# Filters in quadrants of TensorE, sixteen product groups in the delta core, other bank splits and a bias moved

## What was changed

Four parts.

1. Filters: only the lower 64 partitions of each band are loaded, half as wide, so a quarter of the bytes; VectorE copies them to the upper 64. Each 128x128 pair becomes four 64x64 products in the quadrants of TensorE (the band of 64 taps leaves the rest zero), in two phases with a wait on TensorE itself between them. There are four sets of bands instead of two, and most loops are written out.
2. Delta core: the two products by the identity go, 18 groups become 16. The identity is now kept inside N[0] and N[2], and masks are applied by copy_predicated. VectorE makes one more masked tile (`first_turned`), GpSimd one more sum (`T2`), ScalarE one copy less. Loops of GpSimd, ScalarE and VectorE are written out.
3. Rotary attention: 3 + 3 banks instead of 4 + 2, and VectorE reduces one head at a time. The causal layer stays as it was.
4. Mixture: the second bias lies beside the expert's weights and is added by VectorE as it reads the result; the product with ones and the copy of the bias go.

```diff
-MAX_RING, EXP_RING = 4, 2
+        MAX_RING, EXP_RING = (4, 2) if causal else (3, 3)
+        HEADS_AT_ONCE = 2 if causal else 1
...
-                        dve.wait_ge(max_scores, m + 2)
-                        nc.vector.reduce_max(M[:, j % 2, col:col + 9:8],
-                                             max_bank[:, m % MAX_RING:m % MAX_RING + 2, 0:W[t]], AX.X)\
-                            .then_inc(max_done, 1)
+                        for g in range(0, 2, HEADS_AT_ONCE):
+                            m, col = max_head(b, u, g), 4 * (u % 2) + t + 8 * g
+                            dve.wait_ge(max_scores, m + HEADS_AT_ONCE)
+                            nc.vector.reduce_max(M[:, j % 2, col:col + 8 * HEADS_AT_ONCE - 7:8],
+                                                 max_bank[:, m % MAX_RING:m % MAX_RING + HEADS_AT_ONCE, 0:W[t]],
+                                                 AX.X).then_inc(max_done, 1)
...
-                nc.tensor.matmul(down_bank[:, n2, 0:C], ones_row[:, :], own_b2[:, n4, :], start=False, stop=True)\
-                  .then_inc(down_done, 1)
...
-                v.tensor_copy(own_b2[:, n4, :], tile_of(b2, e)).then_inc(own_ready, 1)
...
-                    v.tensor_copy(result[:, n, :], down_bank[:, n % 2, 0:C]).then_inc(result_ready, 1)
+                    v.tensor_tensor(result[:, n, :], down_bank[:, n % 2, 0:C], own[:, n, B2_AT:], ALU.add)\
+                     .then_inc(result_ready, 1)
...
-                    src = bass.AP(tensor=rows.tensor, offset=g * (CH_GROUP * FILTER_PAD),
-                                  ap=[[1, P], [FILTER_PAD, CH_GROUP], [1, REACH]])
-                    sp.dma_start(band[:, 2 * n + j, :, :], src).then_inc(loaded[2 * n + j], 16)
+                    src = bass.AP(tensor=rows.tensor, offset=g * (CH_GROUP * FILTER_PAD) + BLOCK,
+                                  ap=[[1, BLOCK], [FILTER_PAD, CH_GROUP], [1, P]])
+                    for part in (LOW,):
+                        sp.dma_start(band[part, n, j, :, :], src).then_inc(loaded[n][j], 16)
...
-                        nc.tensor.matmul(o, band[:, m, c, 0:P], tiles[:, :, 1:], start=True, stop=False)
-                        last = nc.tensor.matmul(o, band[:, m, c, P:REACH], tiles[:, :, 0:TPS],
-                                                start=False, stop=True)
+                        if phase == j:
+                            nc.tensor.matmul(o[TOP], own[LOW], tiles[LOW, :, 1:], start=fresh, stop=True,
+                                             skip_group_check=True)
+                            last = nc.tensor.matmul(o[LOW], earlier[LOW], tiles[LOW, :, 0:TPS], start=fresh, stop=True,
+                                                    skip_group_check=True)
+                        else:
+                            nc.tensor.matmul(o[LOW], own[TOP], tiles[TOP, :, 1:], start=fresh, stop=True,
+                                             skip_group_check=True)
+                            last = nc.tensor.matmul(o[TOP], earlier[TOP], tiles[TOP, :, 1:], start=fresh, stop=True,
+                                                    skip_group_check=True)
...
+                phase_of(g, n, 0).then_inc(begun, 1)
+                pe.wait_ge(begun, g + 1)
+                pe.sem_inc(waited, 1)
+                phase_of(g, n, 1).then_inc(products, 2)
...
+                    nc.vector.tensor_copy(band[TOP, n, j, :, :], band[LOW, n, j, :, :]).then_inc(doubled, 1)
...
-                products(T_early, U2, eye, True).then_inc(T2_done, 1)
...
-                products(T_late, U[1], eye, True)
...
-                products(T_late, N[2], T_[1], False).then_inc(T_done[2], 1)
+                products(T_late, N[2], T_[1], True).then_inc(T_done[2], 1)
...
-                masked(N[2], late_bank, 3, N_kept[2])
+                choose(N[2], late_bank, 3, N_kept[2])
...
                 masked(first, gram_bank, FIRST, first_ready)
+                dve.wait_ge(T2_ready, r + 1)
+                masked(first_turned, gram_bank, TURNED, turned_ready)
                 turn(V, flat(kqvB[:, V_ROW, :, :]), V_ready)
                 dve.wait_ge(T_done[1], now)
                 turn(U[1], flat(T_early), U_kept[1])
```

More of the change, by code:

```diff
@@ L487, in max_free @@
                     pe.wait_ge(qk_in[to][u // (SLOTS // 2)], loads_before(b, to))
-                if g == 0:
-                    wait_positive(pe, max_done, max_head(b, u, g) // 2 - 1)
+                if g % HEADS_AT_ONCE == 0:
+                    wait_positive(pe, max_done, (max_head(b, u, g) + HEADS_AT_ONCE - MAX_RING) // HEADS_AT_ONCE)
             def max_product(b, u, g):
@@ L715 @@
 B1_AT = 2 * FF
+B2_AT = B1_AT + FC
 ROW = C + 1
@@ L751, in mixture @@
         rowsT = s.sb("rowsT", [P, 2, P])
-        own = s.sb("own", [P, 4, B1_AT + FC])
-        own_b2 = s.sb("own_b2", [1, 4, C])
+        own = s.sb("own", [P, 4, B2_AT + C])
         hidden = s.sb("hidden", [P, 2, FC, P])
@@ L786, in mixture @@
         LOADED = 16 * (3 + E)
-        MADE = 12
+        MADE = 11
         block = s.block()
@@ L808, in _ @@
                              io["w2"][e].rearrange("(q p) c -> p q c", p=P)).then_inc(loaded, 16)
-            sp.dma_start(experts[:, :, B1_AT:], io["b1"]).then_inc(loaded, 16)
-            sp.dma_start(b2[:, :, :], io["b2"].unsqueeze(0)).then_inc(loaded, 16)
+            sp.dma_start(experts[:, :, B1_AT:B2_AT], io["b1"]).then_inc(loaded, 16)
+            sp.dma_start(experts[:, :, B2_AT:], io["b2"].partition_broadcast(P)).then_inc(loaded, 16)
             for n in range(2):
@@ L936, in down @@
                 for f in range(FC):
-                    nc.tensor.matmul(down_bank[:, n2, 0:C], hidden[:, n2, f, :],
-                                     own[:, n4, FF + f * C:FF + (f + 1) * C], start=(f == 0), stop=False)
-                nc.tensor.matmul(down_bank[:, n2, 0:C], ones_row[:, :], own_b2[:, n4, :], start=False, stop=True)\
-                  .then_inc(down_done, 1)
+                    last = nc.tensor.matmul(down_bank[:, n2, 0:C], hidden[:, n2, f, :],
+                                            own[:, n4, FF + f * C:FF + (f + 1) * C], start=(f == 0),
+                                            stop=(f == FC - 1))
+                last.then_inc(down_done, 1)
             pe.wait_ge(places_kept, 1)
@@ L1120, in results @@
                     dve.wait_ge(down_done, k + 1)
+                    dve.wait_ge(result_ready, k + 1)
                     fetch(k + 2, (n + 2) % 4)
@@ L2170, in long_filters @@
     HALF = B * (TPS + 1) // 2
+    BLOCK = P // 2
+    SETS = 4
+    LOW, TOP = slice(0, BLOCK), slice(BLOCK, P)
     with Stage(nc, tag) as s:
-        band = s.sb("band", [P, 4, CH_GROUP, REACH])
+        band = s.sb("band", [P, SETS, 2, CH_GROUP, P])
         flip = s.sb("flip", [P, P])
@@ L2176, in long_filters @@
         flip_bank = s.ps("flip_bank", [P, 2, 2, T])
-        loaded = [s.sem(f"loaded{n}") for n in range(4)]
-        made, step, products = s.sem("flip_made"), s.sem("flip_step"), s.sem("products")
+        loaded = [[s.sem(f"loaded{n}_{j}_") for j in range(2)] for n in range(SETS)]
+        made, step, products, begun = s.sem("flip_made"), s.sem("flip_step"), s.sem("products"), s.sem("begun")
         flip_done, flip_kept = s.sem("flip_done"), s.sem("flip_kept_1")
+        waited = s.sem("waited")
+        doubled = s.sem("bands_doubled")
         kept = [s.sem("kept_short_2"), s.sem("kept_long_2")]
@@ L2186, in _, with load @@
         def _(sp):
-            def load(g, n):
+            def load(g):
+                n = g % SETS
                 for j, name in enumerate(("short", "long")):
                     rows = io[name]
-                    src = bass.AP(tensor=rows.tensor, offset=g * (CH_GROUP * FILTER_PAD),
-                                  ap=[[1, P], [FILTER_PAD, CH_GROUP], [1, REACH]])
-                    sp.dma_start(band[:, 2 * n + j, :, :], src).then_inc(loaded[2 * n + j], 16)
[L2194 to L2200, removed]
+                    src = bass.AP(tensor=rows.tensor, offset=g * (CH_GROUP * FILTER_PAD) + BLOCK,
+                                  ap=[[1, BLOCK], [FILTER_PAD, CH_GROUP], [1, P]])
+                    for part in (LOW,):
+                        sp.dma_start(band[part, n, j, :, :], src).then_inc(loaded[n][j], 16)
+            for g in range(groups):
+                if g >= SETS:
+                    sp.wait_ge(products, 2 * (g - SETS + 1))
+                load(g)
         @block.gpsimd
@@ L2207, in _ @@
                                     base=1 - P, pattern=[[1, P]], channel_multiplier=1).then_inc(made, 1)
[L2209 to L2215, removed]
         @block.tensor
@@ L2226, in turn, with phase_of, body @@
                 last.then_inc(flip_done, 1)
-            def body(i, g, n, ahead):
+            def phase_of(g, n, phase):
+                for c in range(CH_GROUP):
+                    for j in range(2):
+                        o = bank[:, 2 * (n % 2) + j, c * NT:(c + 1) * NT]
```

(133 more changed lines are left out.)

16 lines of the change are left out of this document (7 added, 9 removed).

## The computation

```python
# attention, 16 heads of 8 (layer 0 causal, layer 4 rotary and not causal)
attn = softmax(q @ k.T * scale) ; out = attn @ v
# mixture: each token goes to one of 8 experts
h = gelu(x @ W1[e] + b1[e]) ; y = h @ W2[e] + b2[e]
# delta rule, chunks of 32, 4 heads, per chunk
A = strict_lower(k_beta @ k.T) ; attn_inv = solve_triangular(I + A, I)
u = attn_inv @ v ; w = attn_inv @ k_beta
u_t = u - w @ S ; o = q @ S + tril(q @ k.T) @ u_t ; S = S + k.T @ u_t
# two causal filters per channel over the sequence, 5 and 64 taps
f_short, f_long = causal_conv(v, fir_short), causal_conv(v, fir_long)
```

## Where the time went without the edit

| what | value |
|---|---|
| median time | 5189.65 us |
| span of the profiled execution | 5186.7 us |
| PE (TensorE) busy | 4124.2 us, 80% |
| PEld (weight loads) busy | 2471.7 us, 48% |
| DVE (VectorE) busy | 3058.5 us, 59% |
| ACT (ScalarE) busy | 2390.9 us, 46% |
| POOL (GpSimd) busy | 1881.8 us, 36% |
| DMA packets | 269087, 218.32 MB |

### Its profile

One profiled execution on the slowest core, in us unless ns is written; L12 is line 12 of the kernel. 1 busy time (PEld: TensorE's weight loads), 2 busy tenths in 40 slices (PEclk: granted clock), 3 DMA queues, 4 the chain that ended last, 5 costly groups with the idle time before them and its releaser, 6 DMA issues. The chain is left out here.

```text
span 5186.7 us, 175536 instructions
## 1 busy us (share of the span) xinstructions
PE 4124.2 (80%) x73116; PEld 2471.7 (48%) x73118; DVE 3058.5 (59%) x6492; ACT 2390.9 (46%) x5497; POOL 1881.8 (36%) x2784
## 2 busy tenths in 40 slices
PE   4888888629399999995492999999768799995655
PEld 1333333429255555564480333333246789893224
DVE  5555554334466666664346777777486555505887
ACT  1555555215255555541250777777545333313443
POOL 3343433055355555551653222322012233303442
PEclk8888887569699999996795999999788799987777
DMA  2111110511100000002122111111002211071001
GB/s 75 48 46 47 47 47 26 72 47 53 51 2 2 2 2 2 2 2 39 53 58 63 43 47 43 45 47 44 3 8 80 78 41 40 19 224 54 24 20 34
DMA packets 269087, 218.32 MB, mean 42 GB/s; under 512 B 81635, under 2 KB 237220, under 8 KB 268710
## 3 DMA queue, kind: packets, MB, share of 16 engines
q1 hardware_dynamic: 260006, 195.30, 13.7%
q0 software_dynamic: 8704, 17.91, 1.0%
HBM read 139.32 MB, written 73.28 MB: 41 GB/s over the span
## 5 line engine op out<-in xcount | busy, mean ns | idle before, releaser
L687 DVE TENSOR_REDUCE l_M<-l_max_bank 128x2 f32<-128x1024 f32 (+3 forms) x1024 | 1034.0, 1025 | 612.8 <-PE l_max_bank L501 375.0
L647 ACT ACTIVATE l_probs<-l_exp_bank 128x512 f32<-128x512 f32 (+3 forms) x2048 | 954.3, 521 | 629.5 <-PE l_exp_bank L517 620.1
L517 PE MATMUL l_exp_bank<-l_QS,l_KS 49*128 49x512 bf16 (+3 forms) x2048 | 664.7, 366 | 83.3 <-ACT l_probs L647 69.4
L495 PE MATMUL l_max_bank<-l_KS,l_QS 48*128 48x512 bf16 (+3 forms) x2048 | 607.1, 371 | 72.3 <-DMA l_KS<-l_parts_dram 45.9
L479 PE MATMUL l_out_bank<-l_probs,l_V 128*32 128x256 f32 (+2 forms) x6144 | 559.9, 446 | 23.6 <-ACT l_heads_out L603 21.5
L397 POOL TENSOR_SCALAR_AFFINE_SELECT l_probs<-l_probs 128x256 f32<-128x256 f32 x512 | 208.3, 407 | 536.9 <-ACT l_probs L647 534.5
L517 PEld LDWEIGHTS l_exp_bank<-l_QS,l_KS 49*128 49x128 bf16 x2048 | 176.0, 95 | 374.0 <-ACT l_probs L647 351.3
L495 PEld LDWEIGHTS l_max_bank<-l_KS,l_QS 48*128 48x128 bf16 x2048 | 155.4, 97 | 336.4 <-issue 166.8
L1836 DVE TENSOR_REDUCE l_M<-l_max_bank 128x4 f32<-128x512 f32 x256 | 175.6, 686 | 134.3 <-PE l_max_bank L1650 134.3
L436 POOL TENSOR_TENSOR l_qk<-l_qk,l_cos 128x512 f32<-128x512 f32 x32 | 40.5, 1267 | 575.4 <-ACT l_rot L621 575.4
L479 PEld LDWEIGHTS l_out_bank<-l_probs,l_V 128*32 128x32 f32 x6144 | 134.9, 111 | 210.0 <-issue 166.8
(11 more groups left out here) (422 smaller groups left out, 10322.5 us busy)
## 6 DMA issues: line engine op xcount, KB each, us to landing
l_parts_dram<-l_parts SPq DMA_DIRECT2D x64, 384.0 KB, 2.5
l_fir_band<-in_dr_short_dram SPq DMA_DIRECT2D x16, 1024.0 KB, 5.5
l_fir_band<-in_dr_long_dram SPq DMA_DIRECT2D x16, 1024.0 KB, 8.0
l_QS<-l_parts_dram SPq DMA_DIRECT2D x128, 96.0 KB
l_KS<-l_parts_dram SPq DMA_DIRECT2D x128, 96.0 KB
l_kqv_dram<-l_in_out SPq DMA_DIRECT2D x16, 768.0 KB, 3.6
l_core_ring<-l_kqv_dram SPq DMA_DIRECT2D x48, 256.0 KB, 3.2
l_rows<-main_sorted_in SPq DMA_DIRECT2D x152, 64.5 KB, 1.8
```

Of the source, the lines that this page charges most:

```text
L495: return nc.tensor.matmul(max_bank[:, max_head(b, u, g) % MAX_RING, 0:W[t]], QS[64 * g:64 * g + ROWS, to, i, t * P:(t + 1) * P], KS[64 * g ...
L517: return nc.tensor.matmul(exp_bank[:, exp_head(b, u, n) % EXP_RING, Q0[kb]:T], KS[64 * g:64 * g + ROWS + 1, b.par, i, kb * P:(kb + 1) * P] ...
L647: nc.scalar.activation(probs[:, n, EXP_ORDER[h], Q0[kb]:T], exp_bank[:, e % EXP_RING, Q0[kb]:T], ACT.Exp, scale=float(D) ** -0.5).then_inc ...
L687: nc.vector.reduce_max(M[:, j % 2, col:col + 9:8], max_bank[:, m % MAX_RING:m % MAX_RING + 2, 0:W[t]], AX.X)\
```

## On the chip

New time over old: 0.9602, so faster.

The kernel now takes 4975.68 us, the median of four runs (4968.92 to 4978.91), against 5181.42 us before (the median of four runs, one more than for the 5189.65 us above): a ratio of 0.9602 with a 95% interval from 0.9577 to 0.9626, about 206 us less.

The account below looks back on a forecast made before the run. It took TensorE to set the pace in filters and delta core, and its busy time to limit rotary attention's gain; 85 + 28 + 7 + 15 = 135 us less gave 5055 us, between 4990 and 5115 us.

Parts of the forecast that it names:

- the four terms: Savings claimed by stage: filters 85 us, delta core 28, rotary attention 7, mixture 15.
- a forecast of 7: Rotary attention: three exponential banks, less what VectorE pays for more maxima, taken as 7 us less.
- a limit of 31 us: Rotary attention: TensorE busy 784 of 815 us, so three exponential banks can win 31 us at most.
- VectorE's price: Rotary attention: two maxima over one bank 1.37 us, against 1.23 for one over two; 72 us more on VectorE.
- a term of the sum: Mixture: removing the bias product saves 0.1 us of each of 144 tiles, 15 us less.
- the 85 us of the forecast: Filters: the stage falls from 162 us to 76 us with quadrant products, taken as 85 us less.
- the forecast's 4 us a group: Filters: quadrant records, flips near 1 us and a 0.3 us drain; 16 groups plus some 12 us make 76 us.
- the 162 us: Filters before the change: TensorE busy 154 of 162 us, 1088 records at about 0.15 us each.
- up to 48 us: Delta core: two groups less per turn, 0.36 us each at most over 67 turns, give up to 48 us.
- 18 us: Delta core: the additional masked tile, about 0.26 us on VectorE, gives back some 18 us.
- the last transpose of the turn: Delta core: TensorE waits for the last transpose ending a turn, behind the additional masked tile of about 0.26 us.
- The rival of the forecast: VectorE delays rotary attention 3 us a sequence, eats the core's gain, filters at half clock: 5220 us; slower given 0.02.

## Afterwards

### Why the prediction was wrong

The direction was right, but the forecast said 135 us less, 5055 us, and the change gave about 206 us less, 4975.68 us (ratio 0.9602, interval 0.9577 to 0.9626). The main cause of the measured outcome is time given back to TensorE in four stages: 68 us in rotary attention, 61 us in the two mixtures, 61 us in the filters and 26 us in the delta core. Of these, about 7 us in rotary attention and 13 us in the filters go with a higher granted clock and not with the work itself, by estimates given below. Two of the four terms were sized far too small and one too large.

**Rotary attention: the step that failed most, 68 us against a forecast of 7.** The forecast read TensorE's busy time, 784 of 815 us, as a limit of 31 us on what a third bank for exponentials could win, and it charged VectorE for twice as many maxima. Both steps were wrong.

- A matmul's record lasts 0.39 us here while the next product can start 0.22 us after it (two in a row show 0.60 us), so the end of each record hides idle time, and the busy sum calls a waiting engine full. The list of waits of the same trace had the figure: TensorE's weight loads for exponential products waited 128 us for ScalarE in 785 us of that stage. After the change TensorE is busy 738 of 802 us with the same products. The Trainium skill says the same in "Trainium Kernel Development and Optimization", section Performance Expectations: matmul busy time is a bad metric of the distance to the limit, because matmuls are pipelined. This trace agrees: the stage became 68 us shorter, some 61 of them by the banks, where its busy sum left 31.
- With two banks for exponentials restored and everything else of the change kept, the kernel took 5036.15 us, the stretch 861.7 us against 800.9 us, and TensorE waited 133 us for ScalarE again. So the bank split gives about 61 us. The steady part agrees: from one sequence's turned copy by ScalarE to the next it is 54.4 us before the change, 54.4 us with the two banks restored and 50.7 us with three (3047.62 to 3098.28), and 16 times 3.7 us is 60 us.
- Maxima taken one head at a time gave nothing that shows: with the same banks a sequence takes 54.4 us either way. The other 7 us of the stretch go with TensorE's granted clock, 0.97 before and 0.99 in both later runs; before, it was 0.66 in the 20 us from 3672.5. No run isolates the clock, so these 7 us are an estimate.

Two sequences' turned copies before the change and two with the banks restored; then the stretch of the same two kernels (from and to, length; busy us and instructions of PE, PEld, DVE, ACT and POOL; TensorE's clock, DMA share, GB/s):

```profile
3021.28 0.61 ACT L610 ACTIVATE l_hT<-l_misc 128x512 f32<-128x512 f32 x1
3075.69 0.61 ACT L610 ACTIVATE l_hT<-l_misc 128x512 f32<-128x512 f32 x1
...
3012.80 0.60 ACT L612 ACTIVATE l_hT<-l_misc 128x512 f32<-128x512 f32 x1
3067.48 0.60 ACT L612 ACTIVATE l_hT<-l_misc 128x512 f32<-128x512 f32 x1
...
2852.50:3721.60 869.10, 832.51 (x6826) 282.90 (x6825) 625.47 (x674) 626.78 (x1247) 205.35 (x196) 0.97 0.13 40
2792.70:3654.40 861.70, 823.80 (x6825) 281.52 (x6824) 651.37 (x1155) 626.79 (x1246) 205.41 (x196) 0.99 0.12 41
```

- VectorE's price was nearly nothing. The forecast took 0.686 us for one maximum over one bank from window attention. A record lasts as long here, 0.69 us, but the next one begins before it ends: four run back to back in 2.48 us, where two pairs took 2.39 us before. VectorE's busy time in the stretch grew from 625 to 645 us, not by 72:

```profile
3100.07 2.48 DVE L690 TENSOR_REDUCE l_M<-l_max_bank 128x1 f32<-128x512 f32 x4 [0.34 <-PE l_max_bank L497]
```

**Mixtures: right mechanism, a term of the sum four times too small.** The forecast took 0.1 us a tile for the product with a row of ones; it is worth 0.42 us (61 us over 144 tiles). The trace of the kernel before, in order of time, already showed most of it: from the bias product to the transpose behind it pass 0.41 us.

```profile
2599.48 0.33 PE L927 MATMUL l_t_bank<-main_identity,l_rows 128*128 128x128 f32 x1
...
2600.54 1.06 PE L937 MATMUL l_down_bank<-l_own,l_hidden 128*128 128x128 f32 x8
...
2601.53 0.48 PE L939 MATMUL l_down_bank<-l_own_b,l_ones_row 1*128 1x128 f32 x2
...
2601.94 0.33 PE L927 MATMUL l_t_bank<-main_identity,l_rows 128*128 128x128 f32 x1
```

After the change, 0.89 us lie between the start of the last products and the transpose, with nothing between:

```profile
2559.91 0.27 PE L927 MATMUL l_t_bank<-main_identity,l_rows 128*128 128x128 f32 x1
...
2560.92 1.06 PE L937 MATMUL l_down_bank<-l_own,l_hidden 128*128 128x128 f32 x8
...
2561.81 0.27 PE L927 MATMUL l_t_bank<-main_identity,l_rows 128*128 128x128 f32 x1
```

From transpose to transpose a tile took 2.46 us before and takes 1.90 us here, so the product cost 0.56 us where nothing else holds TensorE: its own 0.41, 0.10 before it and 0.06 behind the transpose. The mean gain is 0.42 us because in some tiles TensorE now waits for others, above all for VectorE's copy of the expert's weights (6.2 us of its weight loads' waits in the first mixture, 4.3 in the second). The granted clock was 1.00 in all these stretches.

With that product alone put back, the 72 tiles take 174.7 us again, to the tenth of a microsecond what they took before; the removed copy of the bias by VectorE gave nothing. With the same product stretched over all 128 rows the tiles take 155 us and the product 0.22 us.
**Filters: 61 us against 85.** Quadrants shortened the stage as forecast in kind, but the forecast took the price of a quadrant record, 0.015 us at four at once, from window attention, whose moving operand lies in neighbouring elements. The filters' moving operand takes every eighth element of 32 bits, 32 bytes apart, and its records start every 0.117 us in a quadrant, twice 0.059 us. With the tokens stored channel by channel the same products start every 0.059 us, their stretch falls from 86.4 to 64.6 us, and the stage ends 23 us earlier, 84 us below the kernel before, close to the 85 us of the forecast. The Trainium skill, "SBUF — State Buffer", section Door 1: The DMA port swizzle, states that accesses run at full bandwidth within 16-byte lines and pay for each new line; this pair of runs agrees, at a factor of two for a stride of 32 bytes. The other terms of the forecast's 4 us a group held: its drain of 0.3 us, for which it showed no row, came out at 0.39 us and its 1 us of flips at 1.27 us, and with neighbouring elements a steady group takes 3.71 us. The quarter of the bytes was not tested alone; before the change TensorE waited 1.6 us for bands in the whole stage, so bytes can hardly have been the limit.

Part of the 61 us is the clock. Before the change TensorE's granted clock was 0.50 (its level of 1.2 GHz) from 4537 to 4573 us while it was busy 35.66 of 36 us, after 4 us in which it was busy for only 0.45; later it was 1.00. After the change it was 1.00 through all 86.4 us of products. Rows before (stretch and length; busy us and instructions of PE, PEld, DVE, ACT and POOL; TensorE's clock, DMA share, GB/s):

```profile
4537.00:4573.00 36.00, 35.66 (x144) 32.17 (x144) 1.38 (x2) 3.30 (x5) 0.00 (x0) 0.50 0.57 178
4590.00:4650.00 60.00, 60.00 (x478) 57.67 (x478) 5.01 (x8) 9.10 (x14) 0.00 (x0) 1.00 0.77 245
```

At 478 records in 60 us all 1088 would have taken about 136 us at full clock; the stretch of products took 149 us. So some 13 of the 61 us, an estimate, are the clock and not the quadrants. The forecast took the 162 us as they stood, at a mean clock of 0.88, and set full-clock prices against them: that share of its 85 us was not reasoned. Why the clock rose sooner after the change, no run shows.

**Delta core: 26 us against 28, for the right reason, with two sizes off that cancel.** The forecast took up to 48 us from two groups of products less, and gave 18 us back for one more masked tile on VectorE. In order of time, a turn before and a turn after. Before:

```profile
4200.20 0.42 PE L2419 MATMUL l_core_late_bank<-l_core_U,l_core_G 32*32 32x32 f32 x29 [0.37 <-issue]
...
4201.78 0.42 PE L2419 MATMUL l_core_T_late_bank<-l_core_T,l_core_N 32*32 32x32 f32 x29
...
4205.28 0.45 PE L2419 MATMUL l_core_S_bank<-l_core_U,l_core_K 32*32 32x32 f32 x32
...
4205.74 0.45 PE L2419 MATMUL l_core_u_bank<-l_core_V,l_core_U 32*32 32x32 f32 x32
```

After:

```profile
4207.76 0.45 PE L2450 MATMUL l_core_S_bank<-l_core_U,l_core_K 32*32 32x32 f32 x32
...
4208.42 0.45 PE L2450 MATMUL l_core_u_bank<-l_core_V,l_core_U 32*32 32x32 f32 x32 [0.21 <-DVE l_core_V L2560]
...
4209.23 0.42 PE L2450 MATMUL l_core_late_bank<-l_core_U,l_core_G 32*32 32x32 f32 x29 [0.35 <-issue]
...
4210.22 0.42 PE L2450 MATMUL l_core_T_late_bank<-l_core_T,l_core_N 32*32 32x32 f32 x29
```

From the first product of a turn (into l_core_late_bank) to the one that begins the third level (into l_core_T_late_bank), 1.58 us became 0.99: the two groups gave 0.59 us. The product with V now starts 0.66 us after the one before it instead of 0.46, and 0.21 us of that is a wait for VectorE's transpose of V, which stands behind the additional masked tile. Over 66 turns that is 39 us against 48 and 13 us against 18, so the sum came closer than its terms, by luck. The net, 0.39 us, times 66 is the measured 26 us; the wait for V shows in 65 turns, 13.6 us in all. The forecast had named the last transpose of the turn as the one that delays TensorE; it is the one of V. No run was made with the masked tile elsewhere, so this split rests on the two traces.

**The rival of the forecast**, VectorE at 85% holding back rotary attention and a longer tail eating the core's gain, did not happen: VectorE is busy 645 of 802 us in rotary attention and the stage is 68 us shorter, although the weight loads' waits for maxima grew from 54 to 120 us. Nor did the filters run at half clock behind the copies; it was the kernel before that ran at 0.50 for 36 us.

### What to carry to other kernels

A full busy row of TensorE is no bound on what a further buffer can win: read the waits of the products and their start-to-start times, and price a product to be removed by the starts of the products around it, not by its record; even its own start to the next (0.41 us here) missed 0.15 of 0.56 us. Before a rate is taken over from another stage, compare the operands' layout there, the stride of the moving operand above all, and the granted clock of both stretches. A tiny product of another shape between large ones can cost more than a full-sized one.

### What was not expected of the hardware

- A product over one row between products of 128 rows held TensorE for 0.41 us to the next start, the same product over 128 rows 0.22 us.
- A moving operand of 32-bit elements 32 bytes apart halved the rate of 64x64 products: 0.117 against 0.059 us a record in each quadrant, at a granted clock of 1.00 and 0.97 in the two stretches.
- ScalarE's copy of 128x640 elements from PSUM took 0.70 us with neighbouring and 1.27 us with strided output.
- After 4 us in which it was busy for 0.45, TensorE in the kernel before ran at a granted clock of 0.50 for 36 us although it was busy 35.66 of them.
